# Projection of a Mamba layer on one core: norm statistics in the FFN before it, another order of its last chunks, row decays in the scan's first step

### Which function is being tuned?

```python
proj = hidden_states @ in_proj_w * mup                    # z 512, xBC 768, dt 64 columns
xBC = silu(conv4(proj[xBC]) + conv_b)                     # causal, 4 taps, by channel
dt = softplus(proj[dt] + dt_bias)
dA = exp(dt * -exp(A_log))
state = state * dA + outer(dt * x, B)                     # scan over tokens, 64 heads
y = C . state + D * x
out = (rmsnorm(y) * norm_w * silu(z)) @ out_proj_w
```

### What was edited?

The norm's means, variances and powers get a place for each of the four groups. The statistics of the projection's groups 0 to 2 are taken in the first FFN (those of group 1 and 2 in its last group), and group 1 is scaled there too; group 3's statistics stay at the projection's start. In groups 0 to 2 a convolution chunk comes before dt; the last group's dt chunk is computed in group 2, behind the convolutions, and the Abs and Exp of the softplus follow there, with one Ln of a single column ahead of the Exp. The last group's chunks are four convolutions, z 0, convolution, z 1, convolution, z 2, z 3, and the softplus, the transposes and the split of the decays are placed among them; the split reads the transposed decays from PSUM by quarters. The `w` buffer, whose first words now hold the softplus, is cleared by GpSimd after the transposes. The row decays' matmuls and exponentials stand in the first step of the scan, in PSUM banks of the scan.

```diff
...
                                        win[:, 0, k, :, :].rearrange("p c n -> p (c n)")[:, c].bitcast(F32), ALU.subtract)
             norm.pool_rstd(pool, GROUPS)
+            norm.pool_rstd(pool, GROUPS + 1)
+            norm.pool_rstd(pool, GROUPS + 2)
             pool.wait_ge(h_lo, GROUPS * FCH)
...
+                        norm.dve_stats(dve, g + 1 if g < GROUPS - 1 else GROUPS + 1)
                     if c == (2 if g else 3):
                         norm.dve_xn(dve, g + 1)
                     dve.wait_ge(h_lo, g * FCH + c + 1)
                 norm.dve_lo(dve, g + 1)
+                if g == GROUPS - 2:
+                    norm.dve_stats(dve, GROUPS)
+                if g == GROUPS - 1:
+                    norm.dve_stats(dve, GROUPS + 2)
+                    norm.dve_xn(dve, GROUPS + 1)
...
     def dve_xn(self, dve, g):
         dve.wait_ge(self.rstd_ok, g + self.base + 1)
         dve.wait_ge(self.pt_ok, g + self.base + 1)
...
+        DT = 10
+        CONV_C = tuple(4 + x for x in CONVS)
+
+        ORDER = [(g, c) for g in range(LAST) for c in (CONV_C[0], DT, *CONV_C[1:], *((DT + 1,) if g == LAST - 1 else ()),
+                                                        0, 1, 2, 3)]
+        ORDER = [(LAST, DT) if c > DT else (g, c) for g, c in ORDER]
+        ORDER += [(LAST, c) for c in (*CONV_C[0:4], 0, CONV_C[4], 1, CONV_C[5], 2, 3)]
+        AT = {chunk: n for n, chunk in enumerate(ORDER)}
...
             dve.wait_ge(w_ok, 1)
+            norm.dve_stats(dve, LAST)
             taps = 0
             for g in range(GROUPS):
                 ahead = g < LAST
-                if ahead:
-                    norm.dve_stats(dve, g + 1)
+                if ahead and g:
+                    norm.dve_xn(dve, g + 1)
                 for n, x in enumerate(CONVS):
-                    if not ahead and n == 2:
+                    if not ahead and n == 0:
                         dve.wait_ge(eA_ok, 1)
                         dve.tensor_scalar(A_col[:, :], A_col[:, :], -1.0, None, ALU.mult).then_inc(A_ok, 1)
                         dve.wait_ge(exp_ok, 1)
                         dve.wait_ge(u_ok, 1)
 
                         dve.scalar_tensor_tensor(e, u[:, :], 1.0, e, ALU.subtract, ALU.subtract).then_inc(nd_ok, 1)
-                    if not ahead and n == 3:
+                    if not ahead and n == 1:
                         dve.wait_ge(nd_ok, 1)
                         dve.wait_ge(ln_ok, 1)
                         dve.tensor_tensor(ln[:, :], ln[:, :], e, ALU.subtract).then_inc(s_ok, 1)
                         dve.wait_ge(s_ok, 1)
                         dve.scalar_tensor_tensor(raw, raw, 0.0, ln[:, :], ALU.max, ALU.add).then_inc(dt_ok, 1)
-                    if not ahead and n == 5:
-                        dve.wait_ge(hi_ok, 1)
-                        dve.tensor_tensor(rest[:, :], a_tok[:, :], part(0), ALU.subtract).then_inc(rest_ok, 1)
-                    dve.wait_ge(ev_ok, g * PCH + n + 2)
+                    if not ahead and n == 3:
+                        dve.wait_ge(hi_ok, GROUPS)
+                        for q in range(GROUPS):
+                            dve.tensor_tensor(by_token(rest_t, q), quarter(norm.pt, q), by_token(ab[:, 0, :, :], q),
+                                              ALU.subtract).then_inc(rest_ok, 1)
+                    if not ahead and n == 4:
+                        dve.wait_ge(hi_ok, GROUPS + 1)
+                        dve.wait_ge(rest_ok, GROUPS)
+                        dve.tensor_tensor(rest[:, :], rest[:, :], part(1), ALU.subtract).then_inc(rest_ok, 1)
+                    dve.wait_ge(ev_ok, AT[g, 4 + x] + 1)
                     dst = conv_out(g, x)
                     for k in range(HALO):
...
-                    if ahead and n == 0:
-                        norm.dve_xn(dve, g + 1)
-                    if ahead and n == 3:
+                    if ahead and n == 1:
                         norm.dve_lo(dve, g + 1)
-            dve.wait_ge(hi_ok, 2)
-            dve.wait_ge(rest_ok, 1)
-            dve.tensor_tensor(rest[:, :], rest[:, :], part(1), ALU.subtract).then_inc(rest_ok, 1)
 
         @block.gpsimd
         def _(pool):
+            norm.pool_rstd(pool, LAST)
             for g in range(LAST):
-                norm.pool_rstd(pool, g + 1)
                 if g == 0:
-                    pool.memset(T["w"][:, :, :], 0.0).then_inc(T["blank"], 1)
                     pool.memset(T["xbd"][:, :, :, :], 0.0).then_inc(T["blank"], 1)
                 for n, x in enumerate(CONVS):
                     pool.wait_ge(tap_ok, (g * XCH + n + 1) * HALO)
                     pool.tensor_copy(pre[:, x, 0:HALO], pre[:, x, GN:GN + HALO]).then_inc(carry_ok, 1)
+            pool.wait_ge(tr_dt, 2)
+            pool.memset(T["w"][:, :, :], 0.0).then_inc(T["blank"], 1)
...
-            for g in range(GROUPS):
-                last = g == LAST
-                for place, c in enumerate(ORDER):
-                    act.wait_ge(mm_ok, g * PCH + place + 1)
-                    src = bank[(g * PCH + place) % 4][:, :]
...
-                        if last:
-                            act.activation(e, raw, ACT.Abs).then_inc(abs_ok, 1)
-                        if g:
-                            silu(g - 1, XCH - 1)
-                    if not last and place == TRANSPOSE_AT + 1:
-                        norm.act_hi(act, g + 1)
-                    if last and place == 2:
-                        act.wait_ge(abs_ok, 1)
-                        act.activation(e, e, ACT.Exp, scale=-1.0).then_inc(exp_ok, 1)
-                        act.activation(A_col[:, :], T["a_col"], ACT.Exp).then_inc(eA_ok, 1)
-                    if last and place == 3:
-                        act.wait_ge(u_ok, 1)
-                        act.activation(ln[:, :], u[:, :], ACT.Ln).then_inc(ln_ok, 1)
-                    if last and place == 4:
-                        act.wait_ge(A_ok, 1)
-                        act.wait_ge(dt_ok, 1)
-                        act.activation(e, raw, ACT.Copy, scale=A_col[:, 0:1]).then_inc(by_head, 1)
...
-                    if place >= 6:
-                        silu(g, place - 6)
-                    if last and place == 6:
-                        act.wait_ge(rest_ok, 1)
-                        act.activation(part(1), rest[:, :], ACT.Copy).then_inc(hi_ok, 1)
-            silu(LAST, XCH - 1)
-            act.wait_ge(rest_ok, 2)
-            act.activation(part(2), rest[:, :], ACT.Copy).then_inc(hi_ok, 1)
-            for n in range(4):
-                act.wait_ge(row_ok, n + 1)
-                act.activation(dl[:, n // 2, n % 2 * 2:n % 2 * 2 + 2, :, :].rearrange("p b t h -> p b (t h)"),
-                               bank[n][:, :].rearrange("p (b t) -> p b t", b=2), ACT.Exp).then_inc(dl_ok, 1)
...
+            for g, c in ORDER:
+                evac(g, c)
+                if c == DT and 0 < g < LAST:
+                    silu(g - 1, XCH - 1)
+                if g < LAST and c == CONV_C[4]:
+                    norm.act_hi(act, g + 1)
+                if g < LAST and c == CONV_C[5]:
+                    silu(g, 0)
+                if g < LAST and c < 4 and (g, c) != (LAST - 1, 3):
+                    silu(g, c + 1)
+                if (g, c) == (LAST, DT):
+                    act.activation(e, raw, ACT.Abs).then_inc(abs_ok, 1)
+                if (g, c) == (LAST - 1, 3):
+                    act.activation(spare[:, :], T["ones"][:, :], ACT.Ln).then_inc(abs_ok, 1)
+                    act.wait_ge(abs_ok, 2)
+                    act.activation(e, e, ACT.Exp, scale=-1.0).then_inc(exp_ok, 1)
+                    act.activation(A_col[:, :], T["a_col"], ACT.Exp).then_inc(eA_ok, 1)
+                if g < LAST:
+                    continue
+                if c == CONV_C[1]:
+                    act.wait_ge(u_ok, 1)
+                    act.activation(ln[:, :], u[:, :], ACT.Ln).then_inc(ln_ok, 1)
+                    silu(LAST - 1, 4)
+                    silu(LAST - 1, 5)
+                if c == CONV_C[2]:
+                    act.wait_ge(A_ok, 1)
+                    act.wait_ge(dt_ok, 1)
+                    act.activation(e, raw, ACT.Copy, scale=A_col[:, 0:1]).then_inc(by_head, 1)
+                if c == 0:
+                    act.wait_ge(tr_dt, 2)
+                    for q in range(GROUPS):
+                        act.activation(by_token(ab[:, 0, :, :], q), quarter(norm.pt, q), ACT.Copy).then_inc(hi_ok, 1)
+                if c == 1:
+                    silu(LAST, 0)
+                    act.wait_ge(rest_ok, GROUPS)
+                    act.activation(part(1), rest[:, :], ACT.Copy).then_inc(hi_ok, 1)
+                if c == 2:
+                    silu(LAST, 1)
+                    silu(LAST, 2)
+                    act.wait_ge(rest_ok, GROUPS + 1)
+                    act.activation(part(2), rest[:, :], ACT.Copy).then_inc(hi_ok, 1)
+                if c == 3:
+                    for q in range(GROUPS):
```

(172 more changed lines are left out.)

26 lines of the change are left out of this document (removed).

### What does the profiler show before the change?

One profiled execution on the slowest core, in us unless ns is written; L12 is line 12 of the kernel. 1 busy time (PEld: TensorE's weight loads), 2 busy tenths in 40 slices (PEclk: granted clock), 3 DMA queues, 4 the chain that ended last, 5 costly groups with the idle time before them and its releaser, 6 DMA issues.

```text
span 534.3 us, 17149 instructions
## 1 busy us (share of the span) xinstructions
PE 476.2 (89%) x7478; PEld 397.3 (74%) x7478; DVE 374.3 (70%) x736; ACT 285.4 (53%) x515; POOL 158.9 (30%) x215
## 2 busy tenths in 40 slices
PE   4899999999989888568899999999978799999996
PEld 3658798888968666556778777787756778898986
DVE  6998846565669998826678888788848847465543
ACT  3668535262349779786566655666545533233231
POOL 1100040303232120006566667657636311000000
PEclk9999999999999999779899999999979999999999
DMA  8950070000000000020000000000440000101011
GB/s 204 237 191 1 1 334 1 1 1 1 0 1 0 2 0 1 1 59 4 4 4 5 4 5 5 4 5 4 159 182 5 2 3 0 40 1 39 1 40 40
DMA packets 7163, 21.31 MB, mean 40 GB/s; under 512 B 688, under 2 KB 5296, under 8 KB 6448
## 3 DMA queue, kind: packets, MB, share of 16 engines
q1 hardware_dynamic: 6688, 18.05, 10.1%
q10 hardware_dynamic: 400, 2.16, 1.8%
HBM read 12.87 MB, written 6.55 MB: 36 GB/s over the span
## 4 chain that ended last, share of the span: by engine, by line
PE 33%; issue 10%; POOL 6%; DVE 3%; ACT 2%; POOLq 0%; DVEq 0%; ACTq 0%
POOL w L1192 5%; PE intra L963 4%; PE seg L843 2%; PE yo L68 2%; PE yo L69 2%; PE yo L70 2%; PE XB L925 1%; PE seg L838 1%; PE new L937 1%; PE XB L896 1%; POOL tmp L1208 1%; PE yo L912 1%; PE BG L68 1%; PE XB L68 1%; PE BG L69 1%
## 5 line engine op out<-in xcount | busy, mean ns | idle before, releaser
L1192 POOL TENSOR_TENSOR w<-xdt,ends 32x512 f32<-32x512 f32 (+3 forms) x63 | 66.5, 1074 | 1.5 <-PE prior L932 1.3
L982 ACT ACTIVATE seg<-seg 128x512 f32<-128x512 f32 x64 | 36.0, 579 | 51.6 <-PE seg L843 51.3
L614 DVE SCALAR_TENSOR_TENSOR cv<-pre,vec,cv 128x512 f32<-128x512 f32 x72 | 53.2, 750 | 6.4 <-ACT cv L657 4.7
L1061 DVE TENSOR_TENSOR mmat<-seg,gs 128x512 f32<-128x512 f32 x64 | 42.4, 684 | 10.5 <-ACT seg L982 10.5
L506 POOL TENSOR_TENSOR n_rstd<-n_ve,m_half 128x4 f32<-128x4 f32 x12 | 13.7, 1145 | 116.9 <-DVE n_ve L502 116.9
L1002 ACT ACTIVATE xbd<-xdt 32x512 f32<-32x512 f32 x64 | 39.9, 624 | 1.2
L963 PE MATMUL intra<-xbd,mmat 128*32 128x32 f32 x2048 | 34.7, 223 | 5.7 <-issue 5.7
L843 PEld LDWEIGHTS seg<-abk,m_seg 96*32 96x32 bf16 x2048 | 21.4, 99 | 23.9 <-DVE mmat L1061 13.9
L963 PEld LDWEIGHTS intra<-xbd,mmat 128*32 128x32 f32 x2048 | 32.3, 152 | 8.5 <-issue 6.6
L995 ACT ACTIVATE f_hT<-f_h 128x512 fp32r<-128x512 f32 (+1 forms) x24 | 15.2, 632 | 41.2 <-DVE f_h L1072 41.2
L68 PE MATMUL pj<-n_xT,win 128*128 128x512 f32 x88 | 34.9, 396 | 1.1 <-PEq L130 1.1
(11 more groups left out here) (242 smaller groups left out, 1448.0 us busy)
## 6 DMA issues: line engine op xcount, KB each, us to landing
wgu_dram<-wgu SPq DMA_DIRECT2D x1, 2816.0 KB, 8.2
wgu<-wgu_dram SPq DMA_DIRECT2D x1, 2816.0 KB, 10.4
out<-x_res SPq DMA_DIRECT2D x4, 512.0 KB, 2.9
x_res<-in_x SPq DMA_DIRECT2D x1, 1536.0 KB, 24.0
wd_dram<-wd SPq DMA_DIRECT2D x1, 1536.0 KB, 11.6
wd<-wd_dram SPq DMA_DIRECT2D x1, 1536.0 KB, 13.5
gu_idx<-in_gu ACTq DMA_DIRECT2D x4, 352.0 KB, 8.0
gu_idx<-in_gu SPq DMA_DIRECT2D x4, 352.0 KB, 12.5
```

The lines of the kernel that those rows point to most:

```text
L614: dve.scalar_tensor_tensor(dst, pre[:, x, k:k + GN].rearrange("p (t c) -> p t c", c=P), cw[:, x, k:k + 1], dst, ALU.mult, ALU.add).then_in ...
L982: act.activation(seg[u_ % 2][:, :, :], seg[u_ % 2][:, :, :], ACT.Exp).then_inc(s["exp_ok"], 1)
L1061: dve.tensor_tensor(mmat[a % 2][:, i, :], seg[u_ % 2][:, :, :], gs[a % 2][:, i].unsqueeze(2).broadcast_to([P, IU, HEADS]), ALU.mult).then_ ...
L1192: pool.tensor_tensor(heads(w[r, n, :]), heads(xdt[a % 2][r, :]), ends[a % 2][r, n * HEADS:(n + 1) * HEADS].unsqueeze(2) .broadcast_to([Q * ...
```

### How fast was the old version?

| | before |
|---|---|
| median of 3 runs | 535.18 us (534.32 to 536.28) |
| the profiled execution: its own time | 536.03 us |
| its span in the trace | 534.3 us |
| PE busy | 476.2 us, 89% |
| PE weight load busy | 397.3 us, 74% |
| DVE busy | 374.3 us, 70% |
| ACT busy | 285.4 us, 53% |
| POOL busy | 158.9 us, 30% |

### What was expected?

VectorE was taken to set the pace in the projection's first three groups, no engine in the last. From 535.2 us, 14.3 off by an earlier scan, 4 added for row decays, a little off for clock: 524.5 us, range 520 to 529.5.

### Faster or slower?

Faster: a run takes 1.1% less time than it did.

| | before | changed |
|---|---|---|
| median | 535.73 us (534.32 to 538.42, 4 runs) | 531.82 us (527.23 to 535.28, 4 runs) |
| ratio | | 0.9894, 95% interval [0.9846, 0.9943] |
| profiled execution, span | 536.03 us, 534.3 us | 530.59 us, 528.9 us |
| first matmul of the projection | 149.79 | 150.60 |
| end of group 2's last tap (VectorE) | 206.23 | 205.38 |

The account below looks back on a forecast made before the run.

Parts of the forecast that it names:

- 5 us off VectorE's path: Projection's first three groups: two of three statistics passes (1.41 us each), small steps and one group's normalisation leave VectorE; 5 us.
- 1 us for a later start: Projection's start: GpSimd's output-weight split waits for a power, ends near 150.5 us, about 1 us behind the present start.
- 10.3 us in the last part of the projection: Last group: softplus beside convolutions, z chunks fill 8.40 us; scan near 227.5 instead of 241.84 us, first groups' terms included.
- 4 us given back in the scan's first step: Scan's first step: 5.33 us of row matmuls and four exponentials enter, TensorE standing about 1.3 us anyway; 4 us charged.
- the full sum of the waits: Waits, rows and the 5 us: not reached, as ScalarE and VectorE each carry about 70 us and wait for each other.
- a better clock: Last group of the projection, granted 0.83 before: a little less than the summed 524.9 us, giving 524.5 us.

### Why was the prediction wrong in size?

The forecast was 524.5 us (520 to 529.5) from 535.2 us. The changed kernel's median of 531.82 us lies above that range, and by the ratio of 0.9894 it gained about 5.7 us instead of 10.7. The direction and the source of the gain were right; three terms of the sum were mis-sized. The sum had 4 us in groups 0 to 2 (5 us off VectorE's path, less 1 us for a later start), 10.3 us in the last part of the projection, and 4 us given back in the scan's first step, so 10.3 us at the scan's second step. The traces have 0.85, 8.3 and 5.7 us, so 3.45 us there. The other 2 us of the measured gain lie behind that step, where the code is the same and traces differ by up to 6 us: no term of the forecast stands for them, and so far the measured gain flatters the change.

**Right: the gain comes from the last part of the projection.** From group 2's last tap to the scan's first transposes it took 35.6 us before and 27.3 after the change, since the softplus runs beside convolutions and the row decays left. With the row decays alone put back it took 29.1 us, so 6.5 us come from the new order; which part of that order gives how much was not tested. That the full sum of the waits wouldn't be won was foreseen; TensorE's wait for the softplus fell from 8.40 to 4.46 us, its stand ahead of the scan stayed (5.65 us, with the split of the decays, the copy of the third part by DMA and the barrier still in turn). The little that was forecast for a better clock didn't come: 0.82 was granted at 212 to 232 us, for 0.83 before.

**The step that failed first: "5 us off VectorE's path" in groups 0 to 2.** VectorE did lose that work (47.77 us busy from the projection's start to group 2's last tap, for 52.49), but group 2's last tap ended only 0.85 us earlier, 1.66 us without the later start. The sum took away work and didn't look at where the change puts VectorE's low part of the norm: behind the second instead of the fourth convolution, where it stands 3.02, 0.69 and 0.68 us until ScalarE has written the high part. With the old place in groups 0 and 1 these 3.7 us of waits went, 2.0 of them came back in group 2 (2.70 us for 0.68), and 1.7 us were won: TensorE has no listed stand left until there. The sum needed the slack of the next engine beside the work taken off the first. TensorE stood 4.87 us in this stretch before (busy 51.57 of 56.44 us), so even all of its slack was less than the 5 us; with the four edits named under the main cause, which leave it one listed stand of 1.28 us, the stretch took 53.15 us, 3.3 us less than before.

**Second: the first step of the scan was charged 4 us and took 5.7.** The charge was 5.33 us of row matmuls, less 1.3 us of a wait that they would fill. The price of the rows held: they ran at half clock before the change (0.50 granted at 236 to 238 us, behind a stand of 5.03 us), and they took 5.0 us in the first step, again at 0.50. What the sum left out lies ahead of them: the step's first masks came 4.8 us behind the scan's start instead of 2.8. The Exp's table load of 1.28 us, which ran beside the row matmuls before, lies open in the step, and after 5.65 us without work the granted clock was 0.50 from the scan's start until 242 us. With unread matmuls in that gap the clock stayed at 1.00: the masks came 4.0 us behind the start, the rows took about half as long, and the step took 7.01 instead of 10.23 us. The page "TensorE: Matmul & The Clock Gate" of the Trainium skill describes in Part 1 a clock of 1.2 or 2.4 GHz that follows how busy the engine was; the trace agrees, with 0.50 and 1.00. With the row decays put back at the projection's end, in the time in which TensorE stands anyway, the second step came 1.9 us earlier: by the traces this part of the change was no gain by itself.

**Third, not in the sum at all: a table load, and the clock at the projection's start.** The Ln of one column ahead of the Exp costs 1.28 us and 0.20 us, for the Exp loads its own table behind it and the large Ln a third time. Without it, and with the clock at 1.00 ahead of it, VectorE's wait there was 0.81 us for 2.30; without it alone, behind a spell of half clock, the wait was 2.42 us. The page "ScalarE: Activation LUTs" of the Trainium skill says in "Table sets: the hidden batching unit" that an Ln and then an Exp need one load, as one set holds both; this trace has three loads for Ln, Exp, Ln, so the measurement decides. And GpSimd's split of the output weight, which the change puts later, was priced rightly against the old start (1 us forecast, 0.81 in the trace), but its follow-up was missed: TensorE then stands 2.2 to 2.3 us instead of 1.06, and in four of five traces (not in the changed kernel's own) the granted clock fell to 0.50 there, which put group 2's last tap 1.4 us later than in the changed kernel's trace, so the 0.85 us above stand without it. With the split put first the stand was 1.06 us, the clock 1.00, and the projection started at 149.09 us, 1.51 us earlier than in the changed kernel.

**Main cause.** The change is faster because the end of the projection is 8.3 us shorter; it stays at half the forecast because it brings new waits of its own: VectorE's for the high part (4.39 us in groups 0 to 2), an open table load and half clock in the scan's first step, a table load ahead of the Exp, and a later start. Four edits answer all of these but the open table load in the scan: the low part late in two groups, no early Ln, TensorE kept at work ahead of the scan, and the split first. With all four the kernel took 524.24 us, a ratio of 0.9825 [0.9788, 0.9862], near the forecast's 0.980. Its trace reaches the scan's second step 8.96 us earlier than the changed kernel's; 3.7 us of that show in the ratios, whose intervals overlap. None of the four edits alone moved the time out of the changed kernel's interval (0.9885 to 0.9901). In traces with the same code from the scan's second to thirteenth step, that stretch took 118.1 to 122.5 us, with TensorE's own gaps and spells of half clock in it; a gain of 1.5 to 3 us is hard to see against that. With the clock kept alone, 3.1 us were ahead at the second step, and 2.7 us were lost again in this stretch (1.2 us of gaps, 1.7 us of busy time, with 0.50 granted at 340 to 342 us); why isn't settled.

### What carries over to other kernels?

When work is taken off the busiest engine, size the gain by the slack of the next engine, and look for every wait that changed its place: an operation moved forward in its engine's order may only wait there. Ahead of a burst of matmuls, count a stand like the 5.65 us here once as a wait and once as half clock behind it. Work that can run in such a gap may be better left there than moved behind it, as the 1.9 us of the row decays show in the trace. Ask of every work that moves what ran beside it and now lies open, as the table load did. A barrier is held by the last of all engines, also by one that does nothing urgent.

### What did the runs show of the hardware that was not expected?

- A stand of TensorE of 1.9 to 2.3 us was followed by half clock in some traces and not in others: at the projection's start (2.2 to 2.3 us) in four of five, ahead of the last dt chunk (2.1 us) in one of five, ahead of the scan with the rows put back (1.93 us) in the one trace, and behind the two stands of 1.9 us in groups 1 and 2 of the kernel before in neither. After stands of 1.06 us at the projection's start (the kernel before, and both runs with the split first) none was seen; behind the 5.65 us ahead of the scan it was there in all four traces that have this stand.
- Ln and Exp each loaded a table of their own in every order that was run: Ln, Exp, Ln made three loads of 1.28 us, Exp, Ln made two.
